# GpSimd takes the older pair's product before the younger pair's subtraction in a pairwise graph layer

**Profile.** The page is one execution under the profiler, slowest core; times in us unless marked ns, Lnnn a source line. Parts: engine busy times, 40 slices in busy tenths (PEclk is TensorE's granted clock), DMA queues, the critical chain, the costliest instruction groups (busy, mean ns, idle before and its releaser), DMA issues.

```text
span 1056.5 us, 13416 instructions
## 1 busy us (share of the span) xinstructions
PE 879.1 (83%) x4356; PEld 451.0 (43%) x4356; DVE 814.4 (77%) x1340; ACT 499.0 (47%) x1046; POOL 403.1 (38%) x268
## 2 busy tenths in 40 slices
PE   4768787878788598888897989998975799998986
PEld 0123232332325234454444445545443334444886
DVE  6996969788885389999979898599999554324586
ACT  1334444445263476667565756556664151111353
POOL 5562536344540056565556455455553100000000
PEclk8886868688896557778768675566675688888898
DMA  9543544444343124324342432332322598995000
GB/s 286 172 140 109 150 120 140 120 140 141 118 126 96 28 81 120 107 79 135 100 119 67 134 100 81 100 100 77 93 78 64 160 328 279 342 344 168 2 16 19
DMA packets 113748, 136.77 MB, mean 129 GB/s; under 512 B 12752, under 2 KB 63568, under 8 KB 113616
## 3 DMA queue, kind: packets, MB, share of 16 engines
q1 hardware_dynamic: 113680, 135.91, 42.4%
HBM read 135.04 MB, written 0.85 MB: 129 GB/s over the span
## 4 chain that ended last, share of the span: by engine, by line
PE 43%; DVE 37%; issue 13%; ACT 5%; DMA 1%; DVEq 0%; SPq 0%; POOL 0%; ACTq 0%; POOLq 0%
PE PS L904 12%; PE PS L990 6%; DVE scratch L587 5%; DVE scratch L598 5%; PE PS L1058 4%; DVE scratch L462 4%; DVE scratch L440 3%; DVE scratch L616 3%; PE PS L925 3%; PE PS L920 3%; PE PS L1041 2%; PE PS L847 2%; DVE scratch L457 2%; DVE scratch L623 2%; PE PS L851 2%
## 5 line engine op out<-in xcount | busy, mean ns | idle before, releaser
L904 PE MATMUL PS<-ring,XA 128*64 128x512 f32 (+1 forms) x728 | 212.5, 699 | 9.7 <-DMA ring<-adjT 9.7
L733 ACT ACTIVATE w<-PS,cst 128x512 uint8<-128x512 f32 (+1 forms) x182 | 113.0, 654 | 190.2 <-PE PS L925 188.0
L302 POOL TENSOR_TENSOR scratch<-scratch,ring 128x512 f32<-128x512 f32 (+2 forms) x98 | 118.8, 1213 | 197.8 <-PE PS L1061 113.8
L990 PE MATMUL PS<-gramX,gramM 66*128 66x512 f32 (+2 forms) x196 | 145.4, 837 | 46.6 <-DVE scratch L606 45.2
L293 POOL TENSOR_TENSOR scratch<-scratch 128x512 f32<-128x512 f32 (+2 forms) x98 | 130.4, 1330 | 64.1 <-ACT scratch L789 64.1
L1058 PE MATMUL PS<-scratch,XB 128*64 128x128 f32 x702 | 143.7, 368 | 1.5 <-DVE scratch L616 1.5
L1061 PE MATMUL PS<-scratch,XB 128*64 128x128 f32 x650 | 131.8, 365 | 0.0
L925 PE MATMUL PS<-scratch,neg 128*128 128x512 bf16 (+1 forms) x168 | 71.1, 425 | 67.4 <-DVE scratch L462 67.2
L788 ACT ACTIVATE scratch<-scratch 128x512 f32<-128x512 f32 (+2 forms) x98 | 57.3, 585 | 137.7 <-DVE scratch L598 137.6
L1058 PEld LDWEIGHTS PS<-scratch,XB 128*64 128x64 f32 x702 | 110.3, 187 | 26.6 <-issue 23.6
L1061 PEld LDWEIGHTS PS<-scratch,XB 128*64 128x64 f32 x650 | 100.7, 185 | 0.0
(11 more groups left out here) (165 smaller groups left out, 1346.0 us busy)
## 6 DMA issues: line engine op xcount, KB each, us to landing
ring<-adjT SPq DMA_DIRECT2D x156, 512.0 KB, 4.7
ring<-adjT SPq DMA_DIRECT2D x176, 256.0 KB, 3.1
ring<-adjT SPq DMA_DIRECT2D x12, 192.0 KB, 2.6
ring<-adjT SPq DMA_DIRECT2D x13, 128.0 KB, 2.1
ring<-adjT SPq DMA_DIRECT2D x14, 64.0 KB, 1.9
XA<-xin SPq DMA_DIRECT2D x1, 832.0 KB, 6.1
gramM<-xT SPq DMA_DIRECT2D x1, 832.0 KB, 14.4
out<-XA SPq DMA_DIRECT2D x6, 128.0 KB, 2.0
```

Source lines behind the costliest of these rows:

```text
L302: nc.gpsimd.tensor_tensor(kdb[k % 2][:, 0:w], hb[k % 2][:, 0:w], slot(L1_BASE + k)[:, 0:w], ALU.mult).then_inc(s_kd, 1)
L733: a.activation(w8[:, J, I0 * P:(I0 + nt) * P], PS[:, 2 + t % 3, 0:nt * P], ACT.Relu, bias=cst[:, 2:3]).then_inc(s_w8, 1)
L904: ins = T.matmul(PS[half * C:(half + 1) * C, ACC[st] + c % 2, 0:w], XA[:, J, 0:C], slot(n)[:, jj * W:jj * W + w], start=first, stop=last, ...
L990: T.matmul(PS[:, 4 + k % 2, 0:w], gramM[0:KG, J * P:(J + 1) * P], gramX[0:KG, A % 2, 0:w], start=True, stop=False, skip_group_check=True). ...
```

**Starting point.**

| what | value |
|---|---|
| time, median of 3 runs | 1067.3 us (1059.16 to 1069.06) |
| the profiled execution's own time, its span | 1058.6 us, 1056.5 us |
| busy: PE, DVE, ACT, POOL | 879.1, 814.4, 499.0, 403.1 us |
| granted TensorE clock, mean | 0.748 of full speed |
| first and last subtraction on GpSimd (L293) | 365.4 and 821.9 us |

**Reference program.**

```python
def _logmap(x, y, c):
    sub = _mobius_add(-x, y, c)
    sub_norm = jnp.maximum(jnp.linalg.norm(sub, axis=-1, keepdims=True), MIN_NORM)
    ...
    arg = jnp.clip(sqrt_c * sub_norm, 0.0, TANH_CLIP)
    return 2.0 / (sqrt_c * lam_x) * jnp.arctanh(arg) * sub / sub_norm
...
w = adj / deg
log_ij = _logmap(x[:, None, :], x[None, :, :], c)
agg = jnp.einsum('ij,ijc->ic', w, log_ij)
transformed = agg @ weight + bias
```

**Patch.** Within a turn of GpSimd's loop the two operations change places. Before, turn s subtracts the logarithms of pair s-2 and then multiplies `hb` of pair s-3 by the adjacency; now it multiplies first. Waits, buffers and sizes stay. In the order of the engine, the subtraction of pair k+1 stood ahead of the product of pair k, and now stands behind it.

```diff
             for s in range(NP_ + 3):
-                k = s - 2
-                if 0 <= k < NP_:
-                    w = PAIRS[k][2] * P
-                    pool.wait_ge(s_l, k + 1)
-                    nc.gpsimd.tensor_tensor(lpb[k % 2][:, 0:w], lpb[k % 2][:, 0:w], lmb[k % 2][:, 0:w],
-                                       ALU.subtract).then_inc(s_L, 1)
                 k = s - 3
                 if 0 <= k < NP_:
                     w = PAIRS[k][2] * P
...
                         pool.wait_ge(s_agg, k - 1)
                     nc.gpsimd.tensor_tensor(kdb[k % 2][:, 0:w], hb[k % 2][:, 0:w], slot(L1_BASE + k)[:, 0:w],
                                        ALU.mult).then_inc(s_kd, 1)
+                k = s - 2
+                if 0 <= k < NP_:
+                    w = PAIRS[k][2] * P
+                    pool.wait_ge(s_l, k + 1)
+                    nc.gpsimd.tensor_tensor(lpb[k % 2][:, 0:w], lpb[k % 2][:, 0:w], lmb[k % 2][:, 0:w],
+                                       ALU.subtract).then_inc(s_L, 1)
```

**Outcome.** The edit cost 1.4% of the run time.

The changed kernel takes 1070.23 us (median of 20 runs, 1061.37 to 1077.22), the kernel before 1058.23 us in the runs beside it (20 runs, 1045.47 to 1072.88). The ratio is 1.0144, interval 1.0112 to 1.0176: slower by 1.4%. (Ratios leave out disturbed runs, those over 1.5% above the fastest of their kernel, so they can differ from the ratio of the medians, here 1.0113.) The profiled execution took 1070.58 us, its span is 1068.5 us at a mean granted TensorE clock of 0.757.

What follows compares the result with a forecast made beforehand. VectorE and TensorE were taken to share the limit of the pairwise layer, about 460 us for 98 pairs. Some 15 late pairs, each keeping a third of 1.1 us, add about 5 us: likeliest 1072 us, range 1060 to 1088.

Steps and rivals of the forecast that it cites:

- the change can only save waits of the subtraction for the logarithms: GpSimd's subtraction in the pairwise layer: no work removed, only these waits can be saved, most of their 64.1 us at layer start.
- L598 ends 1.1 us later where the product is late: VectorE's L598 in the pair at 644.65 us: would begin at 647.19 and end near 647.9, not 646.76.
- nothing is lost where the product starts right behind L598: GpSimd's product and subtraction in the pairwise layer: together 2.54 us, less than VectorE's own turn, so no cost.
- some 15 of the 98 pairs are late enough: Pairwise layer: estimated number of pairs where TensorE holds up the product enough to delay L598; whole loss about 5 us.
- a third of 1.1 us remains of each: Late pairs of the pairwise layer: the share of L598's delay that stays as loss, about 5 us over some 15 pairs.
- slower by over 1%: Whole kernel: the outcome that the changed kernel loses more than 1%, chance 0.37.
- within 1%: Whole kernel: the outcome that the time changes by no more than 1%, chance 0.55.
- idle time that VectorE would have had anyway: VectorE in the pairwise layer: much of L598's delay falls there, as TensorE needs 5.5 us between distance products in that stretch.
- L598 was slowed beside GpSimd: VectorE's L598 after the late product at 644.65 us: ran from 645.00 to 646.76, slowed while GpSimd worked.

**Why the prediction was right on the mechanism, and short on its size.**

**The cause.** The exchange puts GpSimd's subtraction for pair k+1 behind its product for pair k, and that product often waits for TensorE's sum of pair k-2. VectorE's block product L598 needs the subtraction, so it now stands behind TensorE too: 43.4 us in 27 waits, where before it never waited. VectorE gets most of it back (17.0 us less idle ahead of L606, 19.3 us less stretching of its own operations), and the loop of pairs is 6.2 us longer in the profiled executions (470.6 against 464.4 us), 15.0 us in a second pair of them, and some 8 and 13 us where executions with the same granted TensorE clock in the loop are paired (0.67 and 0.70). The kernel is 1.4% slower (1.0112 to 1.0176; the medians of all runs differ by 12.0 us, 1.1%); run again, 1.05% (1.0049 to 1.0162).

**What shows it.** With a third buffer for the product, TensorE no longer holds it up, L598's wait falls to 0.1 us, and the exchange makes no difference (0.9524 with it, 0.9532 without). With L598's need of the subtraction cut out, in both orders alike, the exchanged order is not slower (0.969 against 0.983). So without the wait no loss is left; that the wait by itself makes the whole loss is not shown, as the last paragraph of this section says.

**Point by point.** That the change can only save waits of the subtraction for the logarithms, and that these are worth nothing: right. They fell from 64.1 to 43.2 us, the rest is one wait at the start, and the time did not gain by it. That L598 ends 1.1 us later where the product is late: right, 1.10 us for the pair that the prediction looked at. That nothing is lost where the product starts right behind L598: right, as the kernels with a third product buffer show, where it almost always does and L598 waits 0.1 us in all.

**The term that was too small** is the estimate that some 15 of the 98 pairs are late enough and that a third of 1.1 us remains of each, about 5 us. L598 waited 27 times, 1.6 us each; less the 16.0 us that it runs shorter, that is 27.4 us, on average 1.0 us for each wait. So the price of a late pair was about right and the number of late pairs too small, 15 for 27. What remained of the 27.4 us was 6.2 us in one pair of profiles, 15.0 in another, and 12.0 us in the medians of the runs (1058.23 to 1070.23), which is over two fifths and not a third. So the outcome was slower by over 1%, which had a chance of 0.37, and not within 1%, which had 0.55. The time, 1070.23 us, lies in the range and near the 1072 forecast, but that it is so near is luck: the kernel before was put at 1067.3 us, a median of three runs, and is 1058.23 us over twenty, and these 9.1 us too many made up for the 7 us by which the loss was put too low.

**What gave the wait back** was named only by half: the prediction counted on idle time that VectorE would have had anyway (L606, 45.6 to 28.6 us: right), and saw that L598 was slowed beside GpSimd, but did not draw from it that a waiting L598 is no longer slowed (77.7 to 61.7 us busy).

**What stays open** is why the same wait has not always the same price. Put into the order of before by a semaphore alone, it stood at 36.6 us and cost 0.07% (-0.45 to 0.59); nearly all of it was given back there, in a loop of 466.3 us. With a 2 KB buffer reserved that nothing uses, the order of before lost 1.2% and the exchange on top only 0.2%, although its loop was 7.6 us longer there (468.5 to 476.1 us). So the runs that take the wait away take the loss with it, but adding the wait alone did not bring it back; what sets its price between 0 and 1.4% no run here isolates. Of the 12.0 us between the first two profiled spans, 5.9 lie in the layers ahead of and behind the loop (2.8 and 3.1 us), whose code is the same. Ahead of the loop this is scatter: the profiles have 356.3 to 364.1 us there with the order of before (also with the added wait or the unused buffer) and 359.1 to 363.8 us with the exchange. Behind the loop they have 230.4 to 238.1 and 234.2 to 238.1 us; why was not tried.

**What to carry to other kernels.**

The order of two independent operations on one engine acts as a dependence: an operation that stands behind one that waits for another engine passes that wait on to its own consumers, here 43.4 us in 27 waits. Put the operation whose input comes late last, or give its output another buffer: here the kernels with a third buffer were 4.7 to 4.8% faster than the kernel before in either order, over three times what the order was worth. Look for that gain beside the wait too: in the order of before, which had no wait to lose, VectorE's three stretched operations became 27.3 us shorter, as GpSimd's work came to lie beside others that it does not stretch. And measure a change of a per cent against a control that changes nothing but the layout, since an unused buffer moved this kernel by 1.2%.

**What the runs showed of the hardware that was not expected.**

VectorE's block product L598, two inputs from SBUF, takes 0.68 us alone and up to 1.76 us beside GpSimd, whose product took 1.55 us in that place and 1.26 us at best. L589, one input from SBUF, takes 0.43 us alone and, in the kernel before, up to 1.42 us beside GpSimd. L606, which reads PSUM and one SBUF tile, never took over 0.693 us in 98 executions, also beside GpSimd. With the third product buffer in the order of before, GpSimd worked beside 71 of the 78 full blocks of L606 (40 in the kernel before), 13 of L589 (44) and none of L598 (22), counting overlaps of over 0.2 us; L589's and L598's stretching fell with it (80.7 to 55.3 and 77.7 to 62.5 us busy).

L598 and L606 fit the Trainium skill, SBUF — State Buffer, section "Who interferes with whom": a VectorE instruction with two SBUF inputs contends with a GpSimd instruction that reads SBUF, and one with at most one SBUF input, outside the two-port performance modes, does not. By the same section of the Trainium skill a `tensor_scalar` such as L589 can enter a two-port mode, in which whichever instruction is issued first holds the shared ports for its whole length and the other is blocked. L589's 1.42 us agree with that, but no row shows in which mode it ran.

GpSimd's subtraction of a tile from itself took 1.03 us at best for 128x512, the one of two different tiles 1.26 us. And a buffer of 2 KB per partition that nothing uses made one order slower (1.0117) and left the other as it was (1.0139, and 1.0144 without it), with no row that says why.
